# A recommendation tower: all transposes of a unit moved ahead of its pairwise products, which stand in one block

**Profile.** One profiled execution on the slowest core, in us unless ns is written; L12 is line 12 of the kernel. 1 busy time (PEld: TensorE's weight loads), 2 busy tenths in 40 slices (PEclk: granted clock), 3 DMA queues, 4 the chain that ended last, 5 costly groups with the idle time before them and its releaser, 6 DMA issues.

```text
span 363.9 us, 9804 instructions
## 1 busy us (share of the span) xinstructions
PE 330.6 (91%) x4178; PEld 311.3 (86%) x4178; DVE 247.8 (68%) x298; ACT 210.5 (58%) x282; POOL 246.4 (68%) x262
## 2 busy tenths in 40 slices
PE   0886769889999999999999999999999999989976
PEld 0876659789899989999899989999899889978974
DVE  4999717993589546993589547993589537970324
ACT  3699395534857375654856275644856375649222
POOL 5777777777777777777777777777777777770000
PEclk9999999999999999999999999999999999999989
DMA  7999325543256325463265425462256325320310
GB/s 209 369 339 274 98 52 154 149 102 87 67 146 177 109 54 139 109 174 77 68 154 150 129 55 146 100 180 75 70 153 187 90 54 152 92 59 11 92 35 1
DMA packets 32522, 44.93 MB, mean 123 GB/s; under 512 B 18935, under 2 KB 20607, under 8 KB 32478
## 3 DMA queue, kind: packets, MB, share of 16 engines
q1 hardware_dynamic: 23368, 25.95, 25.0%
q0 software_dynamic: 8192, 16.79, 18.0%
q10 hardware_dynamic: 918, 1.56, 1.4%
HBM read 38.07 MB, written 6.20 MB: 122 GB/s over the span
## 4 chain that ended last, share of the span: by engine, by line
PE 39%; DVE 37%; issue 9%; ACT 6%; DMA 5%; ACTq 1%; SPq 1%; DVEq 0%
DVE hot L717 31%; PE ps_gram L472 14%; PE ps_mix L490 5%; PE ps_feat L452 5%; PE ps_feat L453 4%; DMA held_raw<-in_held 4%; PE ps_mix L524 3%; PE ps_feat L438 3%; ACT feat L608 2%; DVE z_l L762 2%; DMA products_dram<-gram 2%; DVE held_l L702 2%; PE ps_mix L529 1%; PE ps_feat L490 1%; DVE h_l L755 1%
## 5 line engine op out<-in xcount | busy, mean ns | idle before, releaser
L412 POOL DMA_INDIRECT emb<-in_tbl,idx x256 | 245.8, 960 | 80.5 <-issue 76.8
L717 DVE TENSOR_TENSOR hot<-ids_row,ps_rows 128x1024 fp32r<-128x1024 int32 x160 | 185.4, 1211 | 15.4 <-PE ps_feat L453 11.1
L452 PE MATMUL ps_feat<-hot,held_h 128*128 128x256 f32 x640 | 163.1, 293 | 16.3 <-DVE held_l L698 10.2
L608 ACT COPY feat<-ps_feat 128x512 f32<-128x512 f32 x104 | 125.5, 1221 | 72.1 <-PE ps_feat L438 37.6
L453 PE MATMUL ps_feat<-hot,held_l 128*128 128x256 f32 x640 | 157.6, 284 | 0.0
L452 PEld LDWEIGHTS ps_feat<-hot,held_h 128*128 128x128 f32 x640 | 123.1, 192 | 19.6 <-issue 15.2
L453 PEld LDWEIGHTS ps_feat<-hot,held_l 128*128 128x128 f32 x640 | 123.4, 193 | 0.0
L472 PEld LDWEIGHTS ps_gram<-feat 128*54 128x54 f32 x2048 | 54.8, 130 | 13.5 <-issue 8.1
L472 PE MATMUL ps_gram<-feat 128*54 128x54 f32 x2048 | 59.9, 215 | 5.1 <-ACT feat L608 3.6
L438 PE MATMUL ps_feat<-ident,emb 128*128 128x128 f32 x256 | 39.9, 279 | 2.4 <-DMA emb<-in_tbl,idx 2.4
L623 ACT COPY gram<-ps_gram 119x432 f32<-119x432 f32 x64 | 34.9, 546 | 9.6 <-PE ps_gram L472 8.3
(11 more groups left out here) (105 smaller groups left out, 258.2 us busy)
## 6 DMA issues: line engine op xcount, KB each, us to landing
ids_row<-in_ids_h SPq DMA_DIRECT2D x40, 256.0 KB, 4.6
products_dram<-gram SPq DMA_DIRECT2D x30, 189.0 KB
emb<-in_tbl,idx POOLq DMA_INDIRECT x256, 3.0
held_raw<-in_held SPq DMA_DIRECT2D x8, 512.0 KB, 10.6
z_raw<-products_dram SPq DMA_DIRECT2D x84, 26.0 KB
held_raw<-in_held ACTq DMA_DIRECT2D x2, 512.0 KB, 4.6
dense<-in_dense_t SPq DMA_DIRECT2D x8, 128.0 KB
w1z_raw<-in_W_top SPq DMA_DIRECT2D x3, 234.0 KB
```

The costliest lines, as they stand in the source:

```text
L412: pool.indirect_dma_start(emb[:, h, f, :], None, table, bass.IndirectOffsetOnAxis(ap=idx[:, i * UNIT + h, f:f + 1].bitcast(u32), axis=0),) ...
L452: nc.tensor.matmul(dst, held_h[:, o, c, :], hot[:, n % 2, c, :], start=c == 0, stop=False)
L608: nc.scalar.copy(feat_v[:, f, b], src).then_inc(act_out, 1)
L717: nc.vector.tensor_tensor(hot[:, n % 2, chunks, :], bass.AP(ids_row, (n % SLOTS) * UC, [[SLOTS * UC, HR], [0, PC], [1, UC]]), row_nums[:, ...
```

**Starting point.**

| | before |
|---|---|
| time, median of 3 (lowest, highest) | 364.57 us (364.22, 366.21) |
| the profiled execution's span | 363.9 us |
| TensorE matmul busy | 330.6 us, 91% |
| GpSimd busy | 246.4 us, 68% |
| VectorE busy | 247.8 us, 68% |
| ScalarE busy | 210.5 us, 58% |
| granted TensorE clock | 9 tenths or more in all slices but one (8) |

**Computes.**

```python
e = jnp.stack([tbl_0[ids[:, 0]], ..., tbl_25[ids[:, 25]]], axis=1)
combined = jnp.concatenate([e, r_dense_x[:, None, :]], axis=1)
interact = jnp.einsum('bfd,bgd->bfg', combined, combined)
z = interact[:, _TRIU_I, _TRIU_J]
h = jnp.concatenate([z, r_dense_x], axis=1)
h = jnp.maximum(h @ W_top1 + b_top1, 0.0)      # 479 -> 512
h = jnp.maximum(h @ W_top2 + b_top2, 0.0)      # 512 -> 256
y = h @ W_top3                                 # 256 -> 1
```

**Modification.** In every unit but the first all eight banks of transposes stand among the held tables, with layer 1 of the unit before; then comes layer 2, then the eight batches of products in one block, then layer 3. Before, the second four banks and layer 2 stood among the first four batches. The one-hot rows lie in four places of four chunks in place of two places of eight, in the same memory, and each piece is released by itself. The ring for the descriptors of GpSimd's transfers gets 4 KB by an argument. Ids and row numbers of an eleventh table (`often`) are made ready; as `EXTRA_UNITS` is empty, no unit uses it.

```diff
-    PIECES = 2
-    PC = HC // PIECES
-    SLOTS = NH
+    PC = 4
+    PIECES = HC // PC
+    SLOTS = NH + 1
+    HOTS = 4
+    OFTEN = EXTRA_UNITS
...
-        for step in merged((rows[:NB], 0.05, 0.8), (tables, 0, 1), ([("dense", 0)], 0.6, 0.8), (z, 0.58, 0.64),
-                           (l1, 0.74, 1)):
+        first_rows, other_rows = (rows[:NB], rows[NB:]) if later else (rows[:NB], [])
+        for step in merged((first_rows, 0.05, 0.5 if later else 0.8), (other_rows, 0.5, 1), (tables, 0, 1),
+                           ([("dense", 0)], 0.6, 0.8), (z, 0.5, 0.56), (l1, 0.6, 0.92)):
             found.append(step)
-            if step[0] == "held" and step[1] + 2 < NH:
-                found += [("hot", (step[1] + 2, q)) for q in range(PIECES)]
-        found += merged((rows[NB:], 0, 1), (gram[:HALF], 0.1, 1), (l2, 0, 0.7), (following[:PIECES], 0, 1))
-        return found + [("parts", 0)] + merged((gram[HALF:], 0, 1), (l3, 0, 0.1), (following[PIECES:], 0, 1))
+            if step[0] == "held" and step[1] + 2 < len(tables):
+                found += hot_steps(step[1] + 2)
+        if later:
+            found += merged((l2, 0, 1), (following[:PIECES], 0, 1))
+            return found + [("parts", 0)] + merged((gram, 0, 1), (following[PIECES:], 0, 1)) + l3
+        found += merged((rows[NB:], 0, 1), (gram[:HALF], 0.1, 1), (following[:PIECES], 0, 1))
+        return found + [("parts", 0)] + merged((gram[HALF:], 0, 1), (following[PIECES:], 0, 1))
...
-        hot = sb("hot", [HR, 2, HC, UC], f32r)
+        hot = sb("hot", [HR, HOTS, PC, UC], f32r)
...
-                    if c % PC == 0:
-                        pe.wait_ge(hot_made, n * PIECES + c // PC + 1)
...
-                ins.then_inc(hot_used, 1)
+                for q, (first, count) in enumerate(pieces):
+                    n = hot_nth[i, o, q]
+                    pe.wait_ge(hot_made, n + 1)
...
+                    ins.then_inc(hot_used, 1)
...
-                    reached(dve, hot_used, n - 1)
+                reached(dve, hot_used, n - HOTS + 1)
...
+EXTRA_UNITS = ()
...
-    nc = _bacc.Bacc("TRN2", target_bir_lowering=False, num_devices=1)
+    nc = _bacc.Bacc("TRN2", target_bir_lowering=False, num_devices=1, dynamic_dma_scratch_size=4096)
```

More of the change, by code:

```diff
@@ L28, in pairs, with dlrm_tower_kernel @@
     return out
-def dlrm_tower_kernel(nc, x_t, ids_g, ids_h, gathered, held, w1, b1, w2, b2, w3, out):
+def dlrm_tower_kernel(nc, x_t, ids_g, ids_h, gathered, held, often, w1, b1, w2, b2, w3, out):
     fp32 = mybir.dt.float32
@@ L39, in dlrm_tower_kernel @@
     UC = x_t.shape[1]
-    UNITS, NH = ids_h.shape[0], ids_h.shape[1] // UC
+    UNITS, NH = ids_h.shape[0], ids_h.shape[1] // UC - 1
     D = gathered[0].shape[1]
@@ L45, in dlrm_tower_kernel @@
     DENSE = NG
+    EXTRA = NH
     TILE = 128
@@ L67, in dlrm_tower_kernel @@
     HC = held.shape[1] // (NH * D)
-    PIECES = 2
-    PC = HC // PIECES
-    SLOTS = NH
+    EC = often.shape[1] // D
+    PC = 4
+    PIECES = HC // PC
+    SLOTS = NH + 1
     PER_ROW = 2
@@ L75, in dlrm_tower_kernel, with is_last @@
     NB = len(BANKS)
-    NP = -(-NH // 2)
     RING = 3
     GRING = 2
-    assert UNIT == 2 and N1 == 4 and N2 == 2 and NH % 2 == 0
-    assert ZC * ZR == PAIRS and HR == 128 and PC * PIECES == HC and NH % PER_ROW == 0 and GB * M <= BANK
+    HOTS = 4
+    OFTEN = EXTRA_UNITS
+    assert UNIT == 2 and N1 == 4 and N2 == 2 and NH % PER_ROW == 0
+    assert ZC * ZR == PAIRS and HR == 128 and PC * PIECES == HC and GB * M <= BANK
+    assert min(OFTEN, default=2) >= 1
+    def is_last(j):
+        return j == UNITS - 1
     def merged(*spans):
@@ L88, in dlrm_tower_kernel, with tables_of, pieces_of, bank_count @@
     HELD_BACK = [("l1", n) for n in range(N1)] + [("l2", n) for n in range(N2)]
-    def steps(later, last=False):
+    def tables_of(i):
+        return list(range(NH)) + ([EXTRA] if i in OFTEN else [])
+    def pieces_of(o):
+        chunks = EC if o == EXTRA else HC
+        return [(c, min(PC, chunks - c)) for c in range(0, chunks, PC)]
+    def bank_count(i, w):
+        first, count = BANKS[w]
+        return count - 1 if i in OFTEN and first + count == NG else count
+    def hot_steps(o):
+        return [("hot", (o, q)) for q in range(len(pieces_of(o)))]
+    def steps(i):
+        later, last = i > 0, is_last(i)
         rows = [("rows", w) for w in range(UNIT * NB)]
-        tables = [("held", o) for o in range(NH)]
+        tables = [("held", o) for o in tables_of(i)]
         gram = [("gram", b) for b in range(BATCHES)]
@@ L130, in dlrm_tower_kernel @@
-    GV = sum(products_by_vector(b) for b in range(BATCHES))
-    GA = BATCHES - GV
+            if step[0] == "held" and step[1] + 2 < len(tables):
[5 more added lines that the diff above has]
+        return found + [("parts", 0)] + merged((gram[HALF:], 0, 1), (following[PIECES:], 0, 1))
@@ new lines, in dlrm_tower_kernel, with closes_bank @@
+    plan = [steps(i) for i in range(UNITS)]
+    def closes_bank(o):
+        return o % 2 == 1 or o == EXTRA
+    ring_nth = {}
+    copy_nth = {}
+    hot_nth = {}
+    for i in range(UNITS):
+        for kind, k in plan[i]:
+            if kind == "rows":
+                ring_nth[i, kind, k] = len(ring_nth)
+                copy_nth[i, kind, k] = len(copy_nth)
+            elif kind == "dense":
+                copy_nth[i, kind, k] = len(copy_nth)
+            elif kind == "held":
+                if k % 2 == 0:
+                    ring_nth[i, kind, k // 2] = len(ring_nth)
+                if closes_bank(k):
+                    copy_nth[i, kind, k // 2] = len(copy_nth)
+                for q in range(len(pieces_of(k))):
+                    hot_nth[i, k, q] = len(hot_nth)
@@ L133, in dlrm_tower_kernel, with pieces_by, last_piece @@
+    ring_bank = {n: bank for bank, n in ring_nth.items()}
+    def pieces_by(i):
+        return sum(len(pieces_of(o)) for u in range(i) for o in tables_of(u))
+    def last_piece(i, o):
+        return hot_nth[i, o, len(pieces_of(o)) - 1]
     ctx = ExitStack()
@@ L164, in dlrm_tower_kernel @@
         ident = sb("ident", [128, 128], fp32)
-        row_ids = sb("row_ids", [HR, HC], i32)
+        row_ids = sb("row_ids", [HR, HC + EC], i32)
         ids_row = sb("ids_row", [128, SLOTS, UC], i32)
-        hot = sb("hot", [HR, 2, HC, UC], f32r)
+        hot = sb("hot", [HR, HOTS, PC, UC], f32r)
         late = {}
@@ L177, in dlrm_tower_kernel @@
             late_at += 4 * math.prod(shape[1:])
-        assert late_at <= placed_at["hot"] + 4 * 2 * HC * UC
+        assert late_at <= placed_at["hot"] + 4 * HOTS * PC * UC
         held_h = sb("held_h", [HR, NH, HC, D], f32r)
         held_raw, held_l = raw_and_low("held_l", [HR, NH, HC, D])
+        if OFTEN:
+            often_h = sb("often_h", [HR, EC, D], f32r)
+            often_raw, often_l = raw_and_low("often_l", [HR, EC, D])
         feat = sb("feat", [128, UC, F], fp32)
@@ L211, in dlrm_tower_kernel @@
         ps_raw = [banks[0:HR, :, :].rearrange("p n d -> p (n d)") for banks in (ps_mix, ps_gram)]
-        row_nums = ps_rows[0:HR, 0, 0:HC].bitcast(i32)
+        row_nums = ps_rows[0:HR, 0, 0:HC + EC].bitcast(i32)
         first_ids_in = sem("first_ids_in")
@@ L216, in dlrm_tower_kernel @@
         rows_in = [[sem(f"rows_in{h}_{w}") for w in range(NB)] for h in range(UNIT)]
-        ids_row_in = [sem(f"ids_row_in{p}") for p in range(NH // PER_ROW)]
+        ids_row_in = [sem(f"ids_row_in{p}") for p in range(NH // PER_ROW + 1)]
         dense_in = sem("dense_in")
@@ L226, in dlrm_tower_kernel @@
         held_split = sem("held_split")
+        often_in = sem("often_in")
+        often_high = sem("often_high")
+        often_split = sem("often_split")
         raw_copied = sem("raw_copied")
@@ L234, in dlrm_tower_kernel @@
         act_out = sem("act_out")
-        dve_out = sem("dve_out")
         gram_done = sem("gram_done")
         gram_act = sem("gram_act")
-        gram_dve = sem("gram_dve")
         gram_stored = sem("gram_stored")
@@ L262, in copied_out @@
         def copied_out(eng, i, *bank):
[L263 to L266, removed]
+            eng.wait_ge(act_out, copy_nth[i, *bank] + 1)
         last_bank = {("l1", 0): (ps_feat, 0), ("l1", 1): (ps_feat, 1), ("l1", 2): (ps_feat, 2), ("l1", 3): (ps_gram, 0),
@@ L276, in products_out @@
         def products_out(eng, nth):
[L278 to L284, removed]
+            reached(eng, gram_act, nth + 1)
         def products_copy(i, b):
@@ L290, in slot_of @@
         def slot_of(i, bank):
-            return (i * NE + place[bank]) % RING
+            return ring_nth[i, *bank] % RING
         def feature_bank(i, kind, k):
             if kind == "rows":
-                h, (first, n) = k // NB, BANKS[k % NB]
+                h, first, n = k // NB, BANKS[k % NB][0], bank_count(i, k % NB)
                 src = ps_feat[:, slot_of(i, (kind, k)), 0:n * TILE].rearrange("d (f b) -> d f b", f=n)
```

(131 more changed lines are left out.)

**Estimate beforehand.** GpSimd's gathers and TensorE were taken to bound the units; up to 0.7 us a unit might be gained, the tail loses 2.9 us, later work unchanged. Forecast 367.2 us, range 363.6 to 370.0; no explicit sum to 367.2 is given.

**Outcome.** The kernel now needs 3.9% more time.

The kernel after takes 379.18 us (median of 4, from 376.75 to 382.03) where the kernel before takes 365.0 us (median of 4): a ratio of 1.039, 95% interval 1.032 to 1.046. It is slower. The profiled execution spans 377.9 us against 363.9 us.

The account below looks back on a forecast made before the run.

Parts of the forecast that it names:

- the forecast's only loss, 2.9 us behind the last gather: Last unit's tail: with the last transposes ahead of table 9, the last store starts 2.9 us later, at 340.4 us.
- TensorE goes through a unit a little faster, and the gathers hold it at 40.0 us: Each unit: TensorE's 40.69 us shrinks by at most about 0.7 us, until the unchanged gathers, 40.0 us, hold it up.
- The change lets TensorE go a little faster: Each unit: products in one block and one-hot pieces freed singly may remove short VectorE-TensorE waits, at most about 0.7 us.
- the gain of 0.7 us that was forecast as the most: Each unit: the most TensorE could gain, about 0.7 us, before the gathers hold it up.
- Two engines set the pace: Whole units: GpSimd's gathers, 40.0 us for 32, and TensorE, 40.69 us a unit, running just behind them.
- No cost from the smaller ring: GpSimd's gathers: the smaller descriptor ring costs nothing, since every idle time between gathers is the same 0.3 us.
- The work behind the last transposes: Last unit: transposes 0.4, table 9 1.9, copy 1.2, eight product batches 6.9, product copy 0.5 us, after the landing near 329.5.
- the forecast's 340.4: Last unit: predicted start of the last store, 329.5 + 0.4 + 1.9 + 1.2 + 6.9 + 0.5 = 340.4 us.

**Why the prediction was wrong.**

Forecast was 367.2 us (363.6 to 370.0), slower; measured were 379.18 us. The direction was right, the range missed the time, and the loss came by a way that the prediction did not see. That the direction came out was luck: the forecast's only loss, 2.9 us behind the last gather, needs an end that hangs on the gathers, and the end did not.

**The step that failed: TensorE goes through a unit a little faster, and the gathers hold it at 40.0 us.** It took 42.47 us a unit in place of 40.69, and from unit 2 on the gathers held nothing: the last one began at 326.21 us, the last transposes ran at 340.37 us. The main cause of the measured outcome is the new order in the stretch of the tables, in two places of about the same weight. One is the three PSUM banks of the features: eight banks of transposes among five pairs of tables bring two of them around the end of one pair, so that the next pair opens a bank filled 0.44 us earlier, and TensorE waits 0.82 us for its copy of 1.2 us, twice in each of units 2 to 6, three times in the last. The other is the earlier place of z and layer 1: the third part of `z_l` (the low part of the products, made by VectorE for layer 1) stands behind two one-hot pieces of 2.35 us, and layer 1 waits 1.40 us a unit, and once, in unit 1, 3.0 us for low parts of the weights. With the transposes spread so that no bank is reopened so soon the kernel took 374.1 us (372.5 without its slowest run), with z and layer 1 back at their old fractions 373.2 us, with both 365.4 us, beside 366.9 us for the kernel before on that chip. Both waits together are 2 x 0.82 + 1.40 = 3.0 us a unit, and 42.47 - 3.0 = 39.4 us is below the gathers' 40.0; taking away one leaves TensorE the slower of the two (41.3 us a unit with z and layer 1 back). In the kernel with both taken out a unit took 40.24 us. The prediction counted each engine's work in a unit and not the distance between filling a bank and opening it again, although the diff gives the order and the page the copy's 1.22 us.

**"The change lets TensorE go a little faster" had a true part.** With the order of before and only the one-hot places and the ring changed, a unit took 39.97 us in place of 40.7: the gain of 0.7 us that was forecast as the most. The kernel took 364.7 us against 366.9 us on that chip, a ratio of 0.995. The gathers gave most of the gain back, though at the end and not in every unit: TensorE waited for none in the units between and 5.2 us for the last ones.

**"Two engines set the pace" named one too few.** In the kernel before VectorE's one-hot rows are the largest line of the chain that ended last, 31% of the span. TensorE's 40.69 us a unit hung on them: VectorE waited about 1.5 us for a whole table to be done, then worked 20 us without a pause, and layer 1 waited 0.38 us behind it. With pieces released one by one the first wait was 0.57 us and the second was gone. So the trace puts the 0.7 us at the places; no run changes places and ring apart.

**"No cost from the smaller ring" held.** Gathers stay 1.25 us apart after the change, with 0.30 us idle between them.

**The work behind the last transposes was sized right, its start was not.** Forecast were 10.9 us from the last transposes to the store (0.4 + 1.9 + 1.2 + 6.9 + 0.5); measured were 351.41 - 340.37 = 11.04 us. But they were hung on the last gather, near 329.5 us, and began at 340.4. (From the forecast's own terms, 326.78 + 3.0, that landing is 329.8 us, so the sum should have ended at 340.7.) Where the two new waits were taken out, the end did hang on the gathers: the last began at 327.88 us, landed 2.5 us later, and the store began at 339.04 us; the last table stands ahead of the last transposes there, so its 1.9 us fall away from the forecast's 340.4. That a gather's row of 0.94 us ends long before its data are there is also what the Trainium skill says in "Perfetto Trace Analysis", section "DMA Instruction — SWDGE (GPSIMD)": the end shown is that of writing descriptors. By that, the trace agrees: 0.94 us for the row, 2.5 us to the landing.

**What was not looked at: unit 1.** Here 3.7 us were lost, with the waits for gathers (2.32 us) and weights (3.00 us) and a granted clock of 0.78 to 0.88 in the windows of 5 us from 65 to 85 us. How much of the 3.7 us is the clock's was not measured by itself.

**What to carry to other kernels.**

When steps are moved into a stretch that passes its results through a few banks in turn, write the order of fills out and look, for each bank that is opened, how long ago it was filled: if that is less than the copy out of it takes, the engine stands still, however little the copying engine is busy (ScalarE 56% here). A value that comes late, here by a trip through DRAM, has to be looked at together with what stands in front of it on the engine that makes it. And two small waits in one unit can hide each other: taking away one gave back 5.1 or 6.0 us here, taking away both 13.7, since part of the time turns up in front of the next thing that is late.

**What the runs showed of the hardware that was not expected.**

That two waits in unit 1, of 2.3 and 3.0 us, would go with a lower clock: the granted clock was 0.78 over the 5 us around the first, 0.80 around the second, and 1.00 again from 85 us on. With the transposes spread out, one wait of 5.88 us ended at 77.66 us; the granted clock was 0.61 from 75 to 80 us, 0.70 in the next 5 us and 1.00 from 85 us on. In the kernel with z and layer 1 back, where the waits of the same stretch were 0.82, 0.82, 0.55 and 1.21 us, it stayed at 1.00 from 60 to 100 us.
